# Attention scores as pairs of 64-row tiles on unpadded keys, with even and odd heads in separate banks

**Trace summary.** The page is one execution under the profiler, slowest core; times in us unless marked ns, Lnnn a source line. Parts: engine busy times, 40 slices in busy tenths (PEclk is TensorE's granted clock), DMA queues, the critical chain, the costliest instruction groups (busy, mean ns, idle before and its releaser), DMA issues.

```text
span 3182.7 us, 59018 instructions
## 1 busy us (share of the span) xinstructions
PE 2928.6 (92%) x18304; PEld 2197.7 (69%) x18304; DVE 2068.4 (65%) x5093; ACT 1655.9 (52%) x4105; POOL 950.4 (30%) x997
## 2 busy tenths in 40 slices
PE   5989999999999999989999999999999999899897
PEld 3677676766757667676776867668576776767666
DVE  3656666666766666666666666667666666666566
ACT  4427365373744727456274653737447274563635
POOL 4333132331423323233332323324233232332202
PEclk9989999999999999999999999999999999999899
DMA  3230020301203020030300203011030200302000
GB/s 121 73 84 1 25 71 7 88 7 34 55 7 88 8 63 27 9 87 7 85 5 20 75 7 88 7 43 46 7 88 8 71 19 10 85 7 81 7 4 4
DMA packets 146267, 129.96 MB, mean 41 GB/s; under 512 B 11568, under 2 KB 113776, under 8 KB 145520
## 3 DMA queue, kind: packets, MB, share of 16 engines
q1 hardware_dynamic: 145904, 125.47, 14.1%
HBM read 120.19 MB, written 5.24 MB: 39 GB/s over the span
## 4 chain that ended last, share of the span: by engine, by line
PE 48%; issue 22%; POOL 11%; DVE 7%; DMA 6%; ACT 4%; SPq 2%; POOLq 0%; DVEq 0%; ACTq 0%
PE PD L1336 8%; PE PA L1327 8%; PE PD L1328 8%; POOL er L569 6%; DMA er<-scratch 5%; PE PM L1089 4%; POOL er L557 3%; DVE x L1045 2%; PE PA L1107 2%; PE PD L1370 2%; PE PM L1190 2%; POOL rst L498 2%; PE PA L1111 1%; PE PA L1148 1%; PE PD L1107 1%
## 5 line engine op out<-in xcount | busy, mean ns | idle before, releaser
L663 ACT ACTIVATE er<-er,nmx 128x120 f32<-128x120 f32 x1024 | 390.0, 383 | 37.0 <-DVE nmx L884 36.8
L569 POOL TENSOR_TENSOR er<-er,rrc 128x480 f32<-128x480 f32 x256 | 251.2, 986 | 519.7 <-DVE rrc L901 519.7
L641 ACT ACTIVATE er<-er 120x512 f32<-120x512 f32 x256 | 156.7, 627 | 446.1 <-POOL er L557 418.6
L557 POOL TENSOR_TENSOR er<-er,zk 120x512 f32<-120x512 f32 x256 | 263.1, 1046 | 352.4 <-DMA er<-scratch 351.1
L1204 PE MATMUL PD<-qT,kz 128*120 128x128 f32 x2048 | 281.6, 295 | 72.1 <-DVE x L1045 36.4
L688 ACT ACTIVATE oT<-PA 128x512 f32<-128x512 f32 x288 | 170.0, 597 | 331.7 <-PE PA L1327 324.4
L536 POOL TENSOR_TENSOR v_sb<-v_sb,rkh 120x1024 f32<-120x1024 f32 x64 | 122.7, 1919 | 692.9 <-PE PA L1148 683.5
L1204 PEld LDWEIGHTS PD<-qT,kz 128*120 128x120 f32 x2048 | 255.5, 197 | 100.9 <-DVE pT_hid L847 45.2
L985 DVE TENSOR_TENSOR pT_hid<-PD,oT 128x512 f32<-128x512 f32 x288 | 194.2, 688 | 182.4 <-PE PD L1328 133.8
L1327 PE MATMUL PA<-er,w0g_sb 128*128 128x512 f32 x576 | 308.8, 619 | 0.8 <-ACT oT L688 0.8
L847 DVE SCALAR_TENSOR_TENSOR pT_hid<-er,PD 120x512 f32<-120x512 f32 x256 | 174.1, 686 | 206.6 <-ACT er L641 139.9
(11 more groups left out here) (223 smaller groups left out, 5962.3 us busy)
## 6 DMA issues: line engine op xcount, KB each, us to landing
er<-scratch SPq DMA_DIRECT2D x256, 240.0 KB, 3.9
ab<-scratch SPq DMA_DIRECT2D x256, 128.0 KB, 3.3
x_in<-x SPq DMA_DIRECT2D x16, 256.0 KB, 3.9
out<-x SPq DMA_DIRECT2D x16, 256.0 KB, 3.7
c_in<-ctx_in SPq DMA_DIRECT2D x16, 240.0 KB, 4.6
c_raw<-ctx_in SPq DMA_DIRECT2D x16, 240.0 KB, 3.1
mask_in<-mask SPq DMA_DIRECT2D x16, 240.0 KB, 3.3
w0g_sb<-w0g SPq DMA_DIRECT2D x1, 1152.0 KB, 6.0
```

Source lines behind the costliest of these rows:

```text
L557: pool.tensor_tensor(blk, blk, zk[:, n * HB:(n + 1) * HB].unsqueeze(2).broadcast_to([SC, HB, S]), ALU.add).then_inc(zadd, 1)
L569: pool.tensor_tensor(blk, blk, rrc[:, n % RING, :].unsqueeze(2).broadcast_to([128, HB, SC]), ALU.mult).then_inc(pnorm, 1)
L663: last = nc.scalar.activation(row, row, ACT.Exp, bias=nmx[:, n % RING, i:i + 1], scale=DH ** -0.5, accum_out=rsm[:, n % RING, i:i + 1])
```

**Timings so far.**

| What | Value |
|---|---|
| time, median of 3 runs | 3185.11 us (3183.29 to 3196.13) |
| span of the profiled execution | 3182.7 us |
| TensorE matmul (PE) busy | 2928.6 us, 92% |
| TensorE weight load (PEld) busy | 2197.7 us, 69% |
| VectorE (DVE) busy | 2068.4 us, 65% |
| ScalarE (ACT) busy | 1655.9 us, 52% |
| GpSimd (POOL) busy | 950.4 us, 30% |
| chain that ended last | PE 48%, issue 22%, POOL 11%, DVE 7%, DMA 6%, ACT 4% |

**Reference program.**

```python
# layer 0: cosine attention
f_q, f_k, f_v = (project(layernorm(t)) for t in (q, k, v))          # b h n 64
dots = einsum('bhnd,bhmd->bhnm', f_q, f_k)
attn = dots / (qn * kn.transpose(0, 1, 3, 2) + COS_EPS)             # qn, kn: norms of f_q, f_k
out  = einsum('bhnm,bhmd->bhnd', attn, f_v) @ W_out + b_out
# layer 1: softmax attention
Q, K, V = xq @ Wq + bq, xk @ Wk + bk, xv @ Wv + bv                  # split into 16 heads
scores = einsum('bhqd,bhkd->bhqk', Q, K) / sqrt(64)
w   = softmax(where(causal & padding_mask, scores, -inf))
out = einsum('bhqk,bhkd->bhqd', w, V) @ Wo + bo
# each attention is followed by a gated MoE feed-forward: 8 experts, top 2 (layer 0), top 4 (layer 1)
```

**Change tried.** The zero-padded kz becomes kT, unpadded. Each score product contracts over 64 rows: an even head on partitions 0 to 63 and an odd head on 64 to 127, issued in turn, into two banks. A block is now the four even or the four odd heads of eight; two blocks are issued together, once both of their banks are free. Filling kT takes one ScalarE instruction on 128 partitions where kz took two on 64. The order of the heads changes what the layer-0 load of er reads: four rows of 512 bytes that lie apart, where they were adjacent. In layer 1 the first two blocks are issued together at m = 6, and VectorE's handling of both follows the fifth copy of values.

```diff
--- before.py
+++ after.py
...
@@ -156,19 +156,19 @@
 
 def v1_job(j):
 
-    return j + (j > 4) + (j > 5)
+    return j + EARLY * (j > 4)
 
 
 def s1_job(n):
 
     if n < EARLY:
-        return (5, 7)[n]
-    return 2 * NB + n + sum(1 for k in range(D_HALVES) if 2 * k + AV_LAG < n)
+        return 5 + n
+    return 2 * NB + n + sum(1 for k in range(D_HALVES) if 2 * k + AV_LAG + 1 < n)
 
 
 def ov_job(k):
 
-    return 2 * NB + min(2 * k + AV_LAG + 1, BLK) + k
+    return 2 * NB + min(2 * k + AV_LAG + 2, BLK) + k
 
 
 L0B_LATE = 2
...
@@ -275,7 +275,7 @@
         cT, cT_lo = (part[:, 0:TC].rearrange("p (b k) -> p b k", b=NB) for part in (cx_hi, cx_lo))
 
         qT = sb("qT", [128, MT, T])
-        kz = sb("kz", [128, NB, MT, 2, SC])
+        kT = sb("kT", [128, NB, MT, SC])
         v_sb = sb("v_sb", [SC, NB, HD])
         n2 = sb("n2", [128, 2, NB * H])
         lg2 = sb("lg2", [128, 2, NB * H])
...
@@ -405,7 +405,8 @@
             def load_logs(g, n):
 
                 sp.dma_start(er[0:SC, n % RING, :].rearrange("p (h q) -> p h q", h=HB),
-                             scratch[g, n * HB:(n + 1) * HB, :].unsqueeze(0)
+                             scratch[g, (n // 2) * 2 * HB:(n // 2 + 1) * 2 * HB, :]
+                             .rearrange("(h r) q -> r h q", r=2)[n % 2].unsqueeze(0)
                              .broadcast_to([SC, HB, S])).then_inc(zq_loaded[n % RING], 16)
 
             def s_l0a(g, at):
...
@@ -554,7 +554,7 @@
                         input_norms(at.before())
                     pool.wait_ge(zq_loaded[n % RING], at("zq_in", 16 * (n // RING + 1)))
                     blk = er[0:SC, n % RING, :].rearrange("p (h q) -> p h q", h=HB)
-                    pool.tensor_tensor(blk, blk, zk[:, n * HB:(n + 1) * HB].unsqueeze(2).broadcast_to([SC, HB, S]),
+                    pool.tensor_tensor(blk, blk, zk[:].rearrange("p (k h r) -> p k r h", h=HB, r=2)[:, n // 2, n % 2, :].unsqueeze(2).broadcast_to([SC, HB, S]),
                                        ALU.add).then_inc(zadd, 1)
                 p_ln(at, 5)
 
...
@@ -620,8 +620,7 @@
 
                 b, t0 = j // 2, 4 * (j % 2)
                 src = bank(at, job)[:, 0:4 * SC].rearrange("p (t k) -> p t k", t=4)
-                nc.scalar.activation(kz[0:64, b, t0:t0 + 4, 0, :], src[0:64], ACT.Copy)
-                nc.scalar.activation(kz[64:128, b, t0:t0 + 4, 1, :], src[64:128], ACT.Copy).then_inc(a_done, 1)
+                nc.scalar.activation(kT[:, b, t0:t0 + 4, :], src, ACT.Copy).then_inc(a_done, 1)
 
             def a_kt(g, at):
                 log_norms(at.latest("L0A"))
...
@@ -651,9 +650,7 @@
                     nc.scalar.activation(qT[:, m, :], bank(at, 2 + 2 * m), ACT.Identity,
                                          bias=bq_sb[:, m:m + 1]).then_inc(a_done, 1)
                     src = bank(at, 3 + 2 * m)[:, 0:TC].rearrange("p (b k) -> p b k", b=NB)
-                    nc.scalar.activation(kz[0:64, :, m, 0, :], src[0:64], ACT.Identity, bias=bk_sb[0:64, m:m + 1])
-                    nc.scalar.activation(kz[64:128, :, m, 1, :], src[64:128], ACT.Identity,
-                                         bias=bk_sb[64:128, m:m + 1]).then_inc(a_done, 1)
+                    nc.scalar.activation(kT[:, :, m, :], src, ACT.Identity, bias=bk_sb[:, m:m + 1]).then_inc(a_done, 1)
                 for s in range(BLK + AV_LAG):
                     if 1 <= s <= BLK:
                         n = s - 1
...
@@ -888,8 +885,8 @@
                     nc.vector.tensor_copy(v_sb[:, b, half * 512:half * 512 + 512], bank(at, v1_job(j))[0:SC, :]).then_inc(d_done, 1)
                     if j == 4:
                         dve.wait_ge(mask_ready, at("mask", 2))
-                    if j in (4, 5):
-                        masked_scores(j - 4)
+                        for n in range(EARLY):
+                            masked_scores(n)
                 for s in range(EARLY, BLK + 2):
                     if s < BLK:
                         masked_scores(s)
...
@@ -899,7 +896,7 @@
                         n = s - 2
                         dve.wait_ge(exp_ready, at("exp", n + 1))
                         nc.vector.reciprocal(rrc[:, n % RING, :], rsm[:, n % RING, :]).then_inc(rsum, 1)
-                    if s >= AV_LAG and (s - AV_LAG) % 2 == 0 and (s - AV_LAG) // 2 < D_HALVES:
+                    if s > AV_LAG and (s - AV_LAG) % 2 == 1 and (s - AV_LAG) // 2 < D_HALVES:
                         k = (s - AV_LAG) // 2
                         nc.vector.tensor_copy(oT[:, k % 2, :, :], bank(at, ov_job(k)).rearrange("p (m q) -> p m q", m=NB)).then_inc(d_done, 1)
                 if at.section is LOOP:
...
@@ -1179,7 +1176,7 @@
                 for i in range(8):
                     h = 8 * (k % 2) + i
                     last = pe.matmul(dst[64 * (i % 2):64 * (i % 2) + 64, (i // 2) * S:(i // 2 + 1) * S],
-                                     v_sb[:, b, h * DH:(h + 1) * DH], pT[:, (2 * k + i // 4) % RING, i % 4, :],
+                                     v_sb[:, b, h * DH:(h + 1) * DH], pT[:, (2 * k + i % 2) % RING, i // 2, :],
                                      start=True, stop=True)
                 return last
 
...
@@ -1191,19 +1188,35 @@
                                      start=(half == 0 and i == 0), stop=(half == 1 and i == 3))
                 return last
 
+            def key_scores(k, even, odd):
+
+                b = k // 2
+                for i in range(HB):
+                    t = HB * (k % 2) + i
+                    cols = slice(i * S, (i + 1) * S)
+                    up = pe.matmul(even[0:SC, cols], kT[0:64, b, t, :], qT[0:64, t, b * S:(b + 1) * S], start=True, stop=True)
+                    low = pe.matmul(odd[0:SC, cols], kT[64:128, b, t, :], qT[64:128, t, b * S:(b + 1) * S], start=True, stop=True)
+                up.then_inc(d_full, 1)
+                low.then_inc(d_full, 1)
+
+            def query_scores(k, even, odd):
+
+                b = k // 2
+                for i in range(HB):
+                    t = HB * (k % 2) + i
+                    cols = slice(i * SC, (i + 1) * SC)
+                    up = pe.matmul(even[:, cols], qT[0:64, t, b * S:(b + 1) * S], kT[0:64, b, t, :], start=True, stop=True)
+                    low = pe.matmul(odd[:, cols], qT[64:128, t, b * S:(b + 1) * S], kT[64:128, b, t, :], start=True, stop=True)
+                up.then_inc(d_full, 1)
+                low.then_inc(d_full, 1)
+
             def t_l0b(g, at):
                 pe.wait_ge(scaled, 3)
                 for s in range(BLK + 4):
-                    if s < BLK:
-                        b = s * HB // H
+                    if s < BLK and s % 2 == 0:
                         if s == 0:
                             pe.wait_ge(a_done, at("a_done"))
-                        dst = d_bank(at, s_job(s))
-                        for i in range(HB):
-                            h = (s * HB + i) % H
-                            last = pe.matmul(dst[0:SC, i * S:(i + 1) * S], kz[:, b, h // 2, h % 2, :],
-                                             qT[:, h // 2, b * S:(b + 1) * S], start=True, stop=True)
-                        last.then_inc(d_full, 1)
+                        key_scores(s // 2, d_bank(at, s_job(s)), d_bank(at, s_job(s + 1)))
                     if s >= 5 and s % 2 == 1 and (s - 5) // 2 < 2 * NB - L0B_LATE:
                         k = (s - 5) // 2
                         if k == 0:
...
@@ -1237,17 +1250,6 @@
                 turn_tiles(at, 1, c_raw, SC, SC)
                 if at.before().stage() == "L0B":
                     finish_l0b(at.latest("L0B"))
-
-                def scores(n):
-                    b = n * HB // H
-                    dst = d_bank(at, s1_job(n))
-                    if n < EARLY:
-                        pe.wait_ge(a_done, at("a_done", 2 + 4 * (n + 1)))
-                    for i in range(2):
-                        t = (n * HB + 2 * i) % H // 2
-                        last = pe.matmul(dst[:, i * 2 * SC:(i + 1) * 2 * SC], qT[:, t, b * S:(b + 1) * S],
-                                         kz[:, b, t, :, :].rearrange("p r k -> p (r k)"), start=True, stop=True)
-                    last.then_inc(d_full, 1)
 
                 for m in range(MT):
                     rows = slice(m * 128, (m + 1) * 128)
...
@@ -1264,15 +1266,17 @@
                             at("lo", 2) if m == 0 else None).then_inc(a_full, 1)
                     if m >= 2:
                         values(at, v1_job(m - 2), (wv_hi, wv_lo), m - 2)
-                    if m >= 6:
-                        scores(m - 6)
+                    if m == 6:
+                        even, odd = d_bank(at, s1_job(0)), d_bank(at, s1_job(1))
+                        pe.wait_ge(a_done, at("a_done", 2 + 2 * HB))
+                        query_scores(0, even, odd)
                 for j in (2 * NB - 2, 2 * NB - 1):
                     values(at, v1_job(j), (wv_hi, wv_lo), j)
                 for s in range(EARLY, BLK + AV_LAG + 2):
-                    if s < BLK:
```

(14 more changed lines are left out.)

**Predicted.** The prediction took er's loads and TensorE to bound layer 0's attention, and PE, with ACT as floor, layer 1's. 48 us won less 24 lost gave 24 gained: 3160 us, range 3090 to 3220.

**Effect.** Change in run time: +2.7%.

The changed kernel takes 3277.45 us (median of 4; 3271.65 to 3282.85) against 3189.61 us: 1.0274 times the time before, 95% interval 1.0250 to 1.0298. It is 88 us slower, where 3160 was forecast.

What follows compares the result with a forecast made beforehand.

Steps and rivals of the forecast that it cites:

- 48 us won in layer 1: Layer 1's attention: 3 us a group from ScalarE's limit, a key copy and early scores, over 16 groups.
- 24 lost in layer 0: Layer 0's attention: finer loads of er cost 1.5 us a group, 24 us in all, with PE's gain hidden.
- The scores' price: Score products on PE, both layers: at 68 ns each they take 279 us, which takes 260 us off PE.
- The fear that weight loads of the two halves would not overlap: PE's score weight loads, 255.5 us for 2048, get no fewer; without overlap of the halves PE hardly gains.
- the floor: Layer 1's steady attention: ACT's busy 17.62 of 19.40 us limits the gain there to at most 1.8 us.
- the key copies and early scores: Layer 1: 0.66 us for the last key copy saved ahead of the first exponential, some 0.5 us for early scores.
- ScalarE's copies: Layer 1: the last key copy saved ahead of the first exponential wins 0.66 us.
- loads of er in 512-byte pieces: Layer 0's attention: 480 pieces instead of 120, an estimated 5 us a load where it took 3.9.
- the pairs' gain on PE: Layer 0's attention: PE's saving from paired scores was taken as hidden, leaving 1.5 us a group lost.
- The way to a loss: Finer loads pace layer 0, 4 us lost a group; PE's weight loads leave layer 1 unchanged: 3249 us; chance of slower 0.30.

**Why the prediction was wrong.**

The forecast was 3160 us, within 3090 to 3220: a gain of about 24 us, made up of 48 us won in layer 1 and 24 lost in layer 0. The kernel became 88 us slower, 3277.45 against 3189.61 us.

**The main cause.** Scores as 64-row products, issued in pairs, slow layer 1's attention: over 14 groups it takes 646.0 us in place of 573.3, which is 73 of the 88 us. With layer 1's scores put back to one block at a time on 128 rows and all else of the change kept, the kernel took 3213.34 us, 64 us less than the changed one; with layer 0's put back too it took 3194.92 us, so the rest of the change costs next to nothing. (Each score sums two heads there, so these two measure time alone.) Two mechanisms do it.

First, a pair needs two free PSUM banks, which closes a loop over VectorE's masking, the buffers er of masked scores and PE's transposes: 5.22 us for two blocks at full clock in place of 4.61, and 3.1 us over the four rounds from a group's first output projection to its fifth (20.90 in place of 17.81). Issuing the next block's transposes ahead of the projection and the output product, with the pairs kept, brought 34 us back (3243.57 us).

Second, TensorE's clock is at half for longer with these products. With the pairs of layer 1 undone and one block at a time on 64 rows the kernel took 3328.0 us, with 13.7 to 17.1 us of half clock in all but one of 14 layer-1 attentions, in which PE hardly idled; the same order on 128 rows took 3213.34 us and had none. Pauses of PE stood ahead of the falls, so that 64 rows bring the clock down without one is not shown.

In the changed kernel the two mix: its 64-row pairs also leave PE idle for longer at the start of the stage (busy for 3.11 of the 6.41 us ahead of the fall), and the loop may hide part of what the clock costs. Its 85 us at half clock in layer 1's attention can have cost some 43 us by PE's own slowdown, so at least 30 of the 73 us are the loop's and other waits'. That is an estimate; the two were not separated further.

**The scores' price: right in kind, short in size.** The prediction took pairs to run two at a time, at 279 us in place of 538; they took 340, part of it at half clock, 198 us less instead of 260. The fear that weight loads of the two halves would not overlap didn't come true. Weight loads of the changed kernel (start, us): the two of a pair start 0.01 us apart, the next pair 0.11 us later:

```profile
1069.97 0.19 PEld L1208 LDWEIGHTS PD<-kT,qT 64*128 64x128 f32 x1
1069.98 0.19 PEld L1209 LDWEIGHTS PD<-kT,qT 64*128 64x128 f32 x1
1070.08 0.19 PEld L1208 LDWEIGHTS PD<-kT,qT 64*128 64x128 f32 x1
```

The Trainium skill's page "TensorE: Matmul & The Clock Gate", section "The mechanism", says that a weight load overlaps with running products when its rows are another group of the array; this trace agrees for the two halves, with 0.11 us for two load instructions and two product instructions of 120 columns.

**Layer 1: the step that failed.** The prediction read the stage by throughput: ScalarE (ACT), busy for 17.62 of 19.40 us, was taken as the floor, so at most 1.8 us were there to win, and with the key copies and early scores 3 us a group. The mask, the er buffers and the banks were not followed as a chain, so the wait of a pair for its second bank stood at nothing in the sum; and the clock was taken as fixed at the 1.00 of the kernel before. Each group's attention lost 5.2 us on average where 3 were to be won. The last wait had moved from an engine's own work to VectorE and back: VectorE's masking waited 105.4 us for the transposes, in place of 49.2. Waits of the changed kernel, total, times and longest:

```profile
DVE er L875 <- PE PA L1285: 105.4, 179, 1.4
...
PE PD L1208 <- DVE er L875: 66.0, 80, 0.9
```

The Trainium skill's page "TensorEngine Tiling (Array Packing)", section "Gotcha 1: PSUM Pressure", warns that row tiles write to different banks and that software must synchronize them. No run here puts both halves into one bank; what waiting for two of them costs shows in the 66.0 us above, where the kernel before had 0.8 us of idle PE ahead of these scores, and the prediction didn't price it.

**ScalarE's copies: right in kind, of no use.** A key copy on 128 partitions takes 663 ns, like each of the two on 64 partitions before (647 and 657). The 5 us that ScalarE saved in the stage of layer 1's projections (16.84 to 11.85) were not on the path: PE is busy throughout that stage. It became 0.37 us shorter with the early scores in pairs (18.17 to 17.80), and with the copies kept but these scores on 128 rows it took 18.32 us.

**Layer 0: right sign, wrong reason.** 1.5 us a group were to be lost to loads of er in 512-byte pieces, estimated at 5 us each. They land in 3.9 us, as the 2 KB pieces did, and GpSimd waits 339.0 us for them, in place of 351.1 (waits, then issues, of the changed kernel):

```profile
POOL er L557 <- DMA er<-scratch: 339.0, 115, 16.1
...
er<-scratch SPq DMA_DIRECT2D x256, 240.0 KB, 3.9
```

The stage lost 0.6 us a group. With products on 128 rows it takes 511.4 us in 14 groups, against 524.7 with the pairs, 529.8 with one block at a time on 64 rows and 516.1 before. The half clock goes with it, 42 us against 141, 166 and 47. So the pairs' gain on PE was hidden, as forecast, and the half clock of the 64-row products cost a little on top.

**The way to a loss** was named, with 3249 us, but by slow loads of er and by weight loads that would not overlap, neither of which happened; layer 1 was held to be safe from loss.

**What to carry to other kernels.**

When an engine's work is halved in a stage where two others are nearly as full, follow the chain of buffers through the new order before taking the next engine's busy time as the floor: joining two issues makes them wait for the later of two buffers, and whatever stands behind them in the queue may be what frees it. Look at the granted clock by stage after a change in the shape of products, since a cheaper shape can make the others around it dearer, as the output products here (279 to 303 ns). To tell a lost clock from lost overlap, keep order, count and columns and change the shape alone.

**What the runs showed of the hardware.**

With score products of 64 rows TensorE stood at its lower level while it was fully busy: 14.10 busy of 14.10 us at a mean clock of 0.52, in a kernel whose twin with 128 rows stayed at 1.00. The fall came 2.4 us after a pause of 1.62 us; the twin's longest pause there was 1.03 us, and the kernel before kept its clock after 1.33 us. After pauses that are alike (2.88 and 2.90 us ahead of layer 0's attention) it stood at half for 13.7 us with 64 rows and 3.4 with 128. That the rows matter is shown for these orders of products; why they do, and whether mixed in with more 128-row products they would be harmless, was not tried.

Two 64-row products on the two halves of the array, into two banks, run side by side: 0.11 us from pair to pair of instructions of 120 columns. One after another, instructions of the same columns came every 0.11 us each, on 64 rows as on 128:

```profile
1089.00 1.15 PE L1219 MATMUL PD<-kT,qT 64*128 64x120 f32 x8
...
1046.07 1.15 PE L1219 MATMUL PD<-kT,qT 128*128 128x120 f32 x8
```

Four times as many DMA pieces in the loads of er, 512 bytes in place of 2 KB (238428 packets in all in place of 146267), changed nothing in the 3.9 us to landing and little in the wait for it (339.0 in place of 351.1 us).
